# Layer 1's attention: the keys' rests move from VectorE to GpSimd, with waits between GpSimd's steps

**Profile.** How to read it: one execution, slowest core, us unless ns; L and a number is a source line. 1 busy time by engine, 2 the same in 40 slices (tenths; PEclk the granted TensorE clock), 3 DMA queues, 4 the chain that set the end, 5 groups by cost and what they waited for, 6 DMA issues and landing times.

```text
span 2605.1 us, 46348 instructions
## 1 busy us (share of the span) xinstructions
PE 2420.0 (93%) x15944; PEld 1067.1 (41%) x15944; DVE 2160.4 (83%) x2536; ACT 1833.6 (70%) x3651; POOL 1610.8 (62%) x1493
## 2 busy tenths in 40 slices
PE   6899999999999999999999998999998898898887
PEld 3333333333333333333333335666674343343433
DVE  5499999999999999999999988878897667667764
ACT  5576667766677766677667756878888766766663
POOL 1278887878887788878788883300003566556555
PEclk9999999999999999999999998999999999999999
DMA  4000000000000000000000002000000000000000
GB/s 102 1 1 1 1 1 2 1 1 1 1 1 1 1 1 1 1 1 1 1 1 1 1 1 66 2 10 2 2 2 1 1 1 9 1 9 1 9 1 9
DMA packets 29355, 16.44 MB, mean 6 GB/s; under 512 B 8648, under 2 KB 28232, under 8 KB 29128
## 3 DMA queue, kind: packets, MB, share of 16 engines
q1 hardware_dynamic: 29128, 13.49, 2.0%
HBM read 11.39 MB, written 2.10 MB: 5 GB/s over the span
## 4 chain that ended last, share of the span: by engine, by line
PE 69%; DVE 16%; ACT 7%; issue 6%; POOL 1%; DMA 1%; SPq 0%; ACTq 0%; DVEq 0%; POOLq 0%
PE ps L1685 15%; PE ps L1646 8%; PE ps L1647 7%; PE ps L1623 5%; DVE negm L1122 4%; PE ps L2020 4%; DVE big L1136 4%; PE ps L1662 2%; PE ps L1884 2%; PE ps L1748 2%; PE ps L1609 2%; PE ps L1750 2%; PE ps L1749 2%; DVE negm L1363 2%; PE ps L1885 2%
## 5 line engine op out<-in xcount | busy, mean ns | idle before, releaser
L482 POOL TENSOR_TENSOR att_t<-att_t,big 128x512 f32<-128x512 f32 x640 | 824.2, 1288 | 80.6 <-ACT big L739 8.4
L739 ACT ACTIVATE big<-ps 128x512 f32<-128x512 f32 x1024 | 575.7, 595 | 321.4 <-PE ps L1647 316.4
L1122 DVE TENSOR_REDUCE negm<-ps 128x16 f32<-128x1024 f32 x512 | 616.9, 1205 | 71.2 <-PE ps L1624 70.7
L1136 DVE TENSOR_TENSOR big<-big,ps 128x1024 f32<-128x1024 f32 x512 | 608.5, 1210 | 3.5 <-PE ps L1672 3.1
L1685 PE MATMUL ps<-big 128*64 128x512 f32 x2048 | 526.0, 614 | 0.0
L1646 PE MATMUL ps<-qhi,kst 128*128 128x512 f16 x1024 | 393.6, 384 | 10.1 <-ACT big L739 9.2
L1647 PE MATMUL ps<-q,kst 128*128 128x512 f16 x1024 | 389.3, 380 | 0.0
L482 POOL TENSOR_TENSOR att_t<-big 128x512 f32<-128x512 f32 x128 | 161.9, 1265 | 185.6 <-PE ps L1662 132.8
L585 POOL TENSOR_TENSOR att_t<-att_t,vbd 128x512 f32<-128x512 f32 (+1 forms) x192 | 189.2, 1007 | 136.8 <-ACT vbd L981 136.8
L1363 DVE TENSOR_REDUCE negm<-ps 128x1 f32<-128x128 f32 (+7 forms) x256 | 189.4, 752 | 91.2 <-PE ps L1858 89.4
L1623 PE MATMUL ps<-kst,qhi 64*128 64x512 f16 x512 | 198.4, 388 | 26.9 <-DVE negm L1122 25.9
(11 more groups left out here) (259 smaller groups left out, 4635.6 us busy)
## 6 DMA issues: line engine op xcount, KB each, us to landing
x_sb<-in_L_attn_hidden_states SPq DMA_DIRECT2D x4, 512.0 KB, 5.2
big<-in_L_ffn_W SPq DMA_DIRECT2D x8, 256.0 KB, 3.0
big<-in_L_ffn_w SPq DMA_DIRECT2D x4, 512.0 KB, 6.2
big<-in_L_ffn_w SPq DMA_DIRECT2D x8, 256.0 KB, 6.3
out_x<-x_sb SPq DMA_DIRECT2D x4, 512.0 KB, 3.4
big<-in_L_attn_Wqkv SPq DMA_DIRECT2D x1, 768.0 KB, 7.7
big<-in_L_attn_w_q SPq DMA_DIRECT2D x1, 512.0 KB, 5.5
big<-in_L_attn_w_o SPq DMA_DIRECT2D x1, 512.0 KB, 6.4
```

Of the source, the lines that this page charges most:

```text
L482: last = nc.gpsimd.tensor_tensor(w, e[:, 0] if u == 1 else w, e[:, u], ALU.add)
L739: nc.scalar.activation(weights_of(h)[:, u, :], ps[:, 2 + u % 2, :], ACT.Exp).then_inc(e_ready, 1)
L1122: nc.vector.tensor_reduce(negm[h % 2][:, t, 0:16], s_ps.rearrange("p (u c r) -> p c u r", u=U, c=NCH), mybir.AxisListType.XY, ALU.max, neg ...
L1136: nc.vector.tensor_tensor(e, e, ps[:, 5, :].unsqueeze(1).to_broadcast([P, 2, BANK]), ALU.mult).then_inc(p_ready, 1)
```

**Starting point.**

| what | value |
|---|---|
| time, median of 3 runs | 2607.27 us (2607.26 to 2608.49) |
| the profiled execution: time, span | 2607.08 us, 2605.1 us |
| busy over the span: PE, DVE, ACT, POOL | 93%, 83%, 70%, 62% |
| busy in 2200 to 2260 us (layer 1's attention): PE, DVE, ACT, POOL | 54.41, 41.26, 40.63, 39.24 us |
| granted TensorE clock in that stretch | 0.97 |

**Task.**

```python
def _L1_attn_ref(x, Wqkv, Wo):
    H, D, E = 8, 64, 128          # x is (4, 1024, 128)
    qkv = jnp.einsum('bte,fe->btf', x, Wqkv).reshape(B, T, H, 3 * D)
    q, k, v = jnp.split(qkv, 3, axis=-1)
    ...
    q = q + pe[None, None]
    k = k + pe[None, None]
    scores = jnp.einsum('bhtd,bhsd->bhts', q, k) / jnp.sqrt(jnp.asarray(D, q.dtype))
    scores = jnp.where(causal[None, None], scores, jnp.asarray(-jnp.inf, q.dtype))
    probs = jax.nn.softmax(scores, axis=-1)
    attn = jnp.einsum('bhts,bhsd->bhtd', probs, v)
    return jnp.einsum('btf,ef->bte', attn.transpose(0, 2, 1, 3).reshape(B, T, H * D), Wo)
...
x = x + attn * silu(ffn)
```

**Change tried.** VectorE's four `rest` subtractions for each pair are gone. GpSimd has a new function, `lesser_keys`, with the same operands, called right ahead of each `lesser_queries`. GpSimd also waits for the step before each of these pairs of subtractions and behind each of the two. The places in GpSimd's list change as well: block (0, 0) now stands ahead of the sum (2, 1), where it stood behind it; block (0, 1) ahead of the sum (3, 1); block (1, 0) ahead of the sum (5, 0); block (1, 1) ahead of the sum (6, 1).

```diff
--- before.py
+++ after.py
@@ -199,7 +199,6 @@
         VALUES_AT = {42 + 2 * t: t for t in range(T)}
         ASKED_AT = {60: (0, 0), 62: (0, 1), 64: (1, 0), 66: (1, 1)}
         LEADING_AT = {66: (0, 0), 68: (0, 1), 70: (1, 0), 72: (1, 1)}
-        REST_AT = {68: (0, 0), 70: (0, 1), 72: (1, 0), 74: (1, 1)}
         SCORES_AT = {76: ((0, 0), (1, 0)), 80: ((0, 1), (1, 1)), 84: ((0, 2), (1, 2)), 88: ((0, 3), (1, 3)),
                      95: ((0, 4),), 98: ((1, 4),), 101: ((0, 5),), 104: ((1, 5),), 107: ((0, 6),), 110: ((1, 6),),
                      113: ((0, 7),), 116: ((1, 7),)}
@@ -564,9 +563,18 @@
                 pool.wait_ge(qk_hi, 4 * k + 2 * m + half + 1)
                 nc.gpsimd.tensor_tensor(q2s[j][0:D, cols], qkf[m][0:D, cols], qhis[j][0:D, cols], ALU.subtract).then_inc(q_lo_ready, 1)
 
+            def lesser_keys(k, m, half):
+
+                j, cols = k % 2 * 2 + m, slice(half * BANK, (half + 1) * BANK)
+                pool.wait_ge(qk_hi, 4 * k + 2 * m + half + 1)
+                nc.gpsimd.tensor_tensor(kst[0:D, j, cols], qkf[m][D:P, cols], kst[D:P, j, cols], ALU.subtract).then_inc(qk_ready, 1)
+
             for m in range(2):
-                lesser_queries(0, m, 0)
-                lesser_queries(0, m, 1)
+                for half in range(2):
+                    lesser_keys(0, m, half)
+                    pool.wait_ge(qk_ready, 2 * m + half + 1)
+                    lesser_queries(0, m, half)
+                    pool.wait_ge(q_lo_ready, 2 * m + half + 1)
             pool.wait_ge(acc_ready, NT * E1)
 
             def sum_step1(k, s, m):
@@ -591,21 +599,37 @@
                 sum_step1(k, 1, 0)
                 sum_step1(k, 1, 1)
                 sum_step1(k, 2, 0)
+                if k + 1 < PAIRS:
+                    pool.wait_ge(sum1_step, sum_count(k, 2, 0))
+                    lesser_keys(k + 1, 0, 0)
+                    pool.wait_ge(qk_ready, 4 * (k + 1) + 1)
+                    lesser_queries(k + 1, 0, 0)
+                    pool.wait_ge(q_lo_ready, 4 * (k + 1) + 1)
                 sum_step1(k, 2, 1)
-                if k + 1 < PAIRS:
-                    lesser_queries(k + 1, 0, 0)
                 sum_step1(k, 3, 0)
+                if k + 1 < PAIRS:
+                    pool.wait_ge(sum1_step, sum_count(k, 3, 0))
+                    lesser_keys(k + 1, 0, 1)
+                    pool.wait_ge(qk_ready, 4 * (k + 1) + 2)
+                    lesser_queries(k + 1, 0, 1)
+                    pool.wait_ge(q_lo_ready, 4 * (k + 1) + 2)
                 sum_step1(k, 3, 1)
                 if k + 1 < PAIRS:
-                    lesser_queries(k + 1, 0, 1)
+                    pool.wait_ge(sum1_step, sum_count(k, 3, 1))
+                    lesser_keys(k + 1, 1, 0)
+                    pool.wait_ge(qk_ready, 4 * (k + 1) + 3)
+                    lesser_queries(k + 1, 1, 0)
+                    pool.wait_ge(q_lo_ready, 4 * (k + 1) + 3)
                 sum_step1(k, 5, 0)
-                if k + 1 < PAIRS:
-                    lesser_queries(k + 1, 1, 0)
                 sum_step1(k, 5, 1)
                 sum_step1(k, 6, 0)
+                if k + 1 < PAIRS:
+                    pool.wait_ge(sum1_step, sum_count(k, 6, 0))
+                    lesser_keys(k + 1, 1, 1)
+                    pool.wait_ge(qk_ready, 4 * (k + 1) + 4)
+                    lesser_queries(k + 1, 1, 1)
+                    pool.wait_ge(q_lo_ready, 4 * (k + 1) + 4)
                 sum_step1(k, 6, 1)
-                if k + 1 < PAIRS:
-                    lesser_queries(k + 1, 1, 1)
                 sum_step1(k, 7, 0)
                 sum_step1(k, 7, 1)
                 sum_step1(k, 8, 0)
@@ -1344,12 +1368,6 @@
                     dve.wait_ge(qk_ready, 4 * (k - 1) + 2 * m + half + 1)
                 nc.vector.tensor_tensor(qkf[m][:, cols], ps[:, 7, :], pos2[:, cols], ALU.add).then_inc(qkf_ready, 1)
 
-            def rest(k, m, half):
-
-                j, cols = k % 2 * 2 + m, slice(half * BANK, (half + 1) * BANK)
-                dve.wait_ge(qk_hi, 4 * k + 2 * m + half + 1)
-                nc.vector.tensor_tensor(kst[0:D, j, cols], qkf[m][D:P, cols], kst[D:P, j, cols], ALU.subtract).then_inc(qk_ready, 1)
-
             def maxima1(k, m, t):
 
                 dve.wait_ge(s1_psum, 2 * (k * T + t) + m + 1)
@@ -1396,8 +1414,6 @@
                     add_positions(0, *ASKED_AT[n])
                 if n in (64, 65):
                     selectors(n - 64)
-                if n in REST_AT:
-                    rest(0, *REST_AT[n])
                 if n in SCORES_AT:
                     for m, t in SCORES_AT[n]:
                         maxima1(0, m, t)
@@ -1441,13 +1457,10 @@
                 if k + 1 < PAIRS:
                     add_positions(k + 1, 0, 1)
                     add_positions(k + 1, 1, 0)
-                    rest(k + 1, 0, 0)
-                    rest(k + 1, 0, 1)
                 if k and k % 4 == 0:
                     add_gated1(k // 4 - 1, 1)
                 if k + 1 < PAIRS:
                     maxima1(k + 1, 0, 0)
-                    rest(k + 1, 1, 0)
                     add_positions(k + 1, 1, 1)
                     maxima1(k + 1, 1, 0)
                     maxima1(k + 1, 0, 1)
@@ -1456,7 +1469,6 @@
                     maxima1(k + 1, 1, 2)
                     maxima1(k + 1, 0, 3)
                     maxima1(k + 1, 1, 3)
-                    rest(k + 1, 1, 1)
                     maxima1(k + 1, 0, 4)
                 if k < PAIRS:
                     invert1(k, 0)
```

More of the change, by code:

```diff
@@ L593, in _ @@
                 sum_step1(k, 2, 0)
+                if k + 1 < PAIRS:
[4 more added lines that the diff above has]
+                    pool.wait_ge(q_lo_ready, 4 * (k + 1) + 1)
                 sum_step1(k, 2, 1)
+                sum_step1(k, 3, 0)
                 if k + 1 < PAIRS:
-                    lesser_queries(k + 1, 0, 0)
-                sum_step1(k, 3, 0)
+                    pool.wait_ge(sum1_step, sum_count(k, 3, 0))
[3 more added lines that the diff above has]
+                    pool.wait_ge(q_lo_ready, 4 * (k + 1) + 2)
                 sum_step1(k, 3, 1)
                 if k + 1 < PAIRS:
-                    lesser_queries(k + 1, 0, 1)
+                    pool.wait_ge(sum1_step, sum_count(k, 3, 1))
[3 more added lines that the diff above has]
+                    pool.wait_ge(q_lo_ready, 4 * (k + 1) + 3)
                 sum_step1(k, 5, 0)
-                if k + 1 < PAIRS:
-                    lesser_queries(k + 1, 1, 0)
                 sum_step1(k, 5, 1)
                 sum_step1(k, 6, 0)
+                if k + 1 < PAIRS:
[4 more added lines that the diff above has]
+                    pool.wait_ge(q_lo_ready, 4 * (k + 1) + 4)
                 sum_step1(k, 6, 1)
-                if k + 1 < PAIRS:
-                    lesser_queries(k + 1, 1, 1)
                 sum_step1(k, 7, 0)
```

**Predicted.** The prediction took TensorE to bound layer 1's attention. Its terms, 3.4 + 2.8 - 0.5 + 0.7 = 6.4 us for each of 15 pairs, made 96 us: 2703 us, slower, with a range of 2660 to 2745.

**Effect.** The kernel now needs 4.2% more time.

The changed kernel took 2720.0 us (median; 2715.5 to 2720.7) against 2607.9 us for the kernel before beside it: a ratio of 1.042, 95% interval 1.0405 to 1.0442. That is 112 us slower; 2703 us had been forecast, with a range of 2660 to 2745.

A forecast was written before the change was run, and what follows sets the result against it.

The forecast's parts named there:

- TensorE bounds the stage and runs in order; VectorE's relief is off the path: Layer 1's attention: TensorE busy 54.4 of 60 us in one fixed order; VectorE, busy 41 us, was off the path.
- the mean of 1.29 us: VectorE's four subtractions per pair of heads: each priced at 1.29 us by the mean of one form.
- The first rest costs nothing: Rest (0,0) of the keys on GpSimd: falls in its idle time before 2229.31 and costs nothing.
- The rest (1,0) costs 3.4 us per pair: Keys' rest behind GpSimd's sums: done near 2234.7, while its scores stood at 2231.29; about 3.4 us lost.
- The rest (1,1) costs 2.8 us per pair: Keys' rest behind sum (6,0): ends near 2242.8, while its scores stood at 2239.97; another 2.8 us lost.
- Take off 0.5 us that later slack gives back: TensorE's work behind the two waits: nearly full, with little slack to give back; 0.5 us taken off per pair.
- Add 0.7 us for the clock: TensorE's granted clock, 0.97 before: idle time may lower it; 0.7 us added per pair.
- The sum: Attention's pairs of heads: 3.4 + 2.8 - 0.5 + 0.7 = 6.4 us for each of 15 pairs, 96 us.
- The rival, that VectorE's order sets the pair and the change helps: VectorE's four subtractions, up to 5.1 us per pair, come off partly: some 2585 us; chance of faster 0.05.

The follow-up runs named there:

- all rests early: The changed kernel with GpSimd's keys' rests (0,1) and (1,0) moved ahead of the sum (2,1) and (1,1) ahead of the sum (5,1): 2596.7 us.

**Why the prediction was right, and where it was off in size.**

The forecast was 2703 us, slower, for a kernel that took 2720. The main cause of the 112 us is where two subtractions stand in GpSimd's list: the keys' rests (1,0) and (1,1) were put behind sums of exponentials, and TensorE's raw scores of the next pair, with all of TensorE's work behind them, wait for them. With those two moved ahead of the sums (and with them the keys' rest (0,1), as the order of the counts asks, and the queries' rests (0,1) and (1,1)), and all subtractions kept on GpSimd, the kernel took 2596.7 us, 123 us less than the changed one. GpSimd was busy there as long as in the changed kernel (1689 us), so neither its added work nor its sharing with VectorE is the cost.

- **TensorE bounds the stage and runs in order; VectorE's relief is off the path.** The first half held: the changed kernel has 113 us more span though VectorE is 55 us less busy. The second held for the changed kernel but not in general. With the rests early on GpSimd the time is 13 us below the kernel before. Some 8 us of that come without any relief of VectorE, from a subtraction of VectorE that in 8 of 15 pairs took 2.7 to 3.0 us in place of 0.69, while GpSimd worked beside it without a gap. With one step of GpSimd moved, so that it had a gap there, and VectorE's subtractions kept, the kernel took 2601.4 us against 2609.4, and its pairs at a granted clock of 1.00 about 36 us in place of 37.7. No run shows where the other 5 us come from. The prediction had taken the mean of 1.29 us as a price for all four subtractions; it was a mixture of 0.69 and 2.7 to 3.0 for two of them, and the other two take 0.69. What VectorE lost is 54.5 us over 15 pairs, 3.6 us each and not 5.1.
- **The first rest costs nothing.** Right: it ran in GpSimd's idle time, in the seventh pair from 2269.61 us, and TensorE's scores followed at 2270.95, 6.0 us into the pair, where they began 6.1 us into it before.
- **The rest (1,0) costs 3.4 us per pair.** The sum over GpSimd's instructions from 2229.31 on, by durations of rows, gave the end at 5.4 us after the sum (2,1) begins; measured 5.35 in the seventh pair (2275.06 to 2280.41). The scores came 3.47 us late. With the rest (1,1) early and this one left late, the kernel took 2669.0 us, 72 us more than with all rests early, which is 4.8 us per pair; so the wait brings more with it than its own length.
- **The rest (1,1) costs 2.8 us per pair.** Measured 2.88 in the same pair: from the turned score of step 6 to the scores that wait it was 0.98 us before (2238.99 to 2239.97) and is 3.86 now (2289.22 to 2293.08). With this rest alone late the kernel took 2659.8 us, 63 us more than with all rests early, 4.2 us per pair. Over all 15 pairs TensorE's waits for the two rests came to 97.5 us, 6.5 us per pair, where the prediction had 6.2.
- **Take off 0.5 us that later slack gives back.** Too small on the whole, though too large for the seventh pair: there the loss went from 7.41 us at the second wait to 7.31 at the end, so 0.1 came back, and TensorE had been busy 15.89 of 16.68 us. Over 15 pairs TensorE's idle time, without the two new waits, shrank from 77.1 to 61.5 us, 1.0 us per pair. Of these 15.5 us, 6.7 are a wait of scores for VectorE's maxima (15.3 us before, 8.6 after) and 6.9 are five idle places of 1.3 to 1.5 us that are gone. Those five, and the three waits of 2.0 to 2.3 us for the maxima, stood in the eight pairs in which VectorE's subtraction took 2.7 us or more.
- **Add 0.7 us for the clock.** The direction was right, the size low; this is the term that was off most. Over 15 pairs TensorE was busy 531.6 us for the same 2868 matmuls that took 502.3, at a mean granted clock of 0.89 in place of 0.98: 2.0 us per pair. Eight of the 15 pairs had run at 1.00 before and none did after. In the seventh pair, which was at 0.95 before, TensorE needed 1.06 us more between the two waits, at a granted clock of 0.73 where it had been 0.93: it had idled 2.5 us, worked 2 us at the lower level (1.2 GHz), and idled again for 3.3 us in the new wait, and ran on at 1.2 GHz behind it. With the first 2.5 us of that wait filled by 11 matmuls whose product is thrown away, the work behind it ran at 1.00 in this pair, the granted clock over 15 pairs rose from 0.89 to 0.95, and the kernel took 2709.7 us, 10 us less. TensorE: Matmul & The Clock Gate of the Trainium skill (Part 1, What's actually happening) says that the throttled rate is the default and that activity releases it; the trace agrees, with 512-column matmuls 0.43 us apart behind the idle time and 0.22 us in the kernel whose wait was filled.
- **The sum.** 6.4 us per pair and 96 us were forecast; the 15 pairs grew by 111 us, 7.4 us each. Per pair, the waits made 6.5 us (6.2 forecast), the clock 2.0 (0.7) and what came back 1.0 (0.5). So the missing 1.0 us is 1.3 us of clock and 0.3 of waits, less 0.5 of slack: two terms were off by more than the sum shows, and partly cancelled.
- **The rival, that VectorE's order sets the pair and the change helps,** was given 2585 us. It didn't win, but a part of it is real: in eight pairs of the kernel before, one subtraction that held VectorE up made the pair longer. A gap in GpSimd's work removes that as well, with VectorE's subtractions kept.

What stays open: no run has the keys' rests on GpSimd without the waits around each subtraction. From the traces each is worth about 0.1 us of GpSimd's time: from the keys' rest at 2279.26 to the queries' at 2280.48 is 1.22 us with a wait, and from a queries' rest at 2230.09 to the next step at 2231.21 in the kernel before is 1.12 us without one, for a duration of 1.15 in both. The kernel before, with the queries' rests at the new places and with eight of the twelve waits, took 2603.4 us against 2609.5, so two thirds of the waits cost little if anything.

**What to carry to other kernels.**

When work moves to an engine that looks idle, its busy share says little: find who waits for each result, note when it was ready before, and add up what stands ahead of it in the new engine's order. Put a result that the bounding engine awaits as soon as its inputs are there, ahead of work that nobody awaits soon; here the same four subtractions on GpSimd made the kernel 112 us slower in one order and left it 13 us faster in another. Behind an idle place of TensorE, count the lower clock as well, and look at a mean of durations by its least and greatest before it serves as a price. Price a term over all turns of a loop: the one pair looked at closely here gave 1.1 us for the clock and 0.1 for the slack, and the mean of 15 pairs 2.0 and 1.0.

**What the runs showed of the hardware.**

A subtraction of VectorE with both inputs in SBUF took 0.69 us alone and 2.67 to 2.69 us when it started while GpSimd was in a subtraction, with a sum right behind: it began at 2351.16, and ended at 2353.83, 0.55 us after GpSimd's second instruction (2353.28). Where it started 0.05 us before the end of yet another sum ahead of those two, it took 2.95 us (2159.40 to 2162.35, with GpSimd done at 2161.79). GpSimd's instructions kept their usual 1.15 and 1.26 us. So VectorE seems to have done most of its 0.69 us of work behind all of them, not only behind the one that ran. In the opposite order, a sum of GpSimd that started 0.01 us after VectorE's subtraction took 1.81 us in place of 1.27. SBUF — State Buffer of the Trainium skill (Who interferes with whom) says that a VectorE instruction with two SBUF inputs contends with a GpSimd instruction that reads SBUF, and that the order of issue decides which of the two blocks. The two orders in these traces agree with that; that a waiting VectorE instruction is passed over by GpSimd's next one is what the 2.67 us add.

The lower clock came in some stretch of all 15 pairs of the changed kernel (0.83 to 0.96 per pair) and in 7 of 15 before, and it moves with the idle places. With the first wait filled, the stretch of 3.4 us at 0.54 turned up behind the second wait in the pair shown. The same idle place can be followed by either level: in the seventh pair, behind 2.5 us of idle time, matmuls of 512 columns came 0.42 to 0.43 us apart in the changed kernel and 0.21 to 0.22 us apart in the one with the wait filled.
